# Four-layer attention and FFN kernel: bank roles, projection placement and entry of the third cross-attention

## The edit

In batches 0 to 2 the two banks of the values and the two of the projections, transposes and outputs swap with each group; the last batch keeps banks 4 and 5. A projection is two matmuls one behind the other, and the values of its step are made one step later. The 15 projections and 15 turns have lists of steps of their own, in the entry's order of tiles (queries tenth and eleventh). The output transposes run at the group's second step and not its third. In the entry ScalarE's root takes the scale 1/8 and the epsilon, the reciprocal moves behind the root, ScalarE casts the hi halves, VectorE copies the values and all queries, and the add of the six other row tiles moves to batch 0's first step; their norm goes two tiles at a time into steps 3, 6 and 9. The memset of the second query buffer moves into step 45. A "combine" is one VectorE scalar_tensor_tensor of 128 x 256 per row tile, and is itself unchanged.

```diff
         STEPS3 = NG * MC
-        OUT_AT = 2
+        OUT_AT = 1
+        REST_NORM = (3, 6, 9)
+        CLEAR_AT = 45
         REST_TURN = [5, 8, 11]
-        APART = 6
-
-        def beside(at):
-
-            return {q * APART + at: q for q in range(N3)}
-
-        FIRST_HALF, SECOND_HALF, SQUARES, POWER, PAIRS, TURN = (beside(at) for at in (0, 3, 4, 5, 12, 15))
-        assert max(TURN) < STEPS3 - 3
+        STARTS3 = [1, 7, 14, 19, 24, 31, 37, 43, 49, 55, 61, 67, 73, 79, 85]
+        TURNS3 = [17, 22, 29, 34, 42, 46, 50, 58, 63, 70, 76, 82, 88, 95, 99]
+        assert len(STARTS3) == len(TURNS3) == N3 and STEPS3 == 104
+        assert all(0 < at % MC < MC - 1 for at in STARTS3 + TURNS3)
+
+        def beside(first, at):
+
+            return {step + at: q for q, step in enumerate(first)}
+
+        PROJECT, SQUARES, POWER, PAIRS = (beside(STARTS3, at) for at in (0, 1, 2, 11))
+        TURN = beside(TURNS3, 0)
+
+        def sofar(table, s):
+            return sum(1 for at in table if at < s)
+
+        def value_banks(group):
+
+            return (4, 5) if group % 2 == 0 or group >= (B - 1) * NG else (6, 7)
+
+        def side_banks(group):
+            return (6, 7) if value_banks(group) == (4, 5) else (4, 5)
...
             def square(p):
-                query = ORDER[p] >= MC
-                act.wait_ge(l3_kv, QUERIES_AT + TB if query else p + 1)
+                act.wait_ge(l3_kv, QUERIES_AT + TB if ORDER[p] >= MC else p + 1)
                 need(act, l3_msd, p - PT + 1)
-                act.activation(l3_raw[p % PT][:, :], source(p)[:, 0:D], ACT.Square).then_inc(l3_kvd, 2 if query else 1)
-
-            def value(p):
-                act.activation(l3_v0[:, ORDER[p], :, :].rearrange("p h d -> p (h d)"), source(p)[:, D:2 * D], ACT.Copy)\
-                    .then_inc(l3_kvd, 1)
+                act.activation(l3_raw[p % PT][:, :], source(p)[:, 0:D], ACT.Square).then_inc(l3_kvd, 2)
             def root(p):
                 act.wait_ge(l3_msd, p + 1)
-                need(act, l3_hid, p - PT + 1)
-                act.activation(l3_rs[p % PT][:, :], l3_ms[p % PT][:, :], ACT.Sqrt).then_inc(l3_rsd, 1)
+                need(act, l3_nd, p - PT + 1)
+                act.activation(l3_rs[p % PT][:, :], l3_ms[p % PT][:, :], ACT.Sqrt, bias=rms_eps[:, 0:1], scale=1.0 / D3)\
+                    .then_inc(l3_rsd, 1)
...
-            def queries(p):
-                act.wait_ge(l3_init, 1)
-                act.wait_ge(l3_T, p + 1)
-                for n in range(HG):
-                    dst, src = query_part(ORDER[p], n)
-                    ins = act.activation(dst, src, ACT.Copy)
-                ins.then_inc(l3_qd, 1)
-
-            def turned(p):
-                if ORDER[p] < MC:
-                    keys(p)
-                elif ORDER[p] == MC:
-                    queries(p)
+            def high(p):
+                act.wait_ge(l3_nd, p + 1)
+                need(act, l3_T, p - 1)
+                hi, _, _, both = pair_parts(p)
+                act.activation(hi, both, ACT.Copy).then_inc(l3_hid, 1)
...
                 square(p)
-                if ORDER[p] < MC:
-                    value(p)
                 if p >= 1:
                     root(p - 1)
-                if p >= PT:
-                    turned(p - PT)
+                if p >= PT and ORDER[p - PT] < MC:
+                    keys(p - PT)
+                if p >= 1:
+                    high(p - 1)
             root(N3 - 1)
+            act.preload_act_table(ACT.Exp)
             for p in range(N3 - PT, N3):
-                turned(p)
-            act.preload_act_table(ACT.Exp)
+                if p == N3 - PT + 1:
+                    high(N3 - 1)
+                if ORDER[p] < MC:
+                    keys(p)
...
             def mean(p):
-                v.wait_ge(l3_kvd, 2 * p + (2 if ORDER[p] >= MC else 1))
+                v.wait_ge(l3_kvd, 2 * p + 2)
                 need(v, l3_rsd, p - PT + 1)
-                ms = l3_ms[p % PT][:, :]
-                dve_steps.then(v, v.tensor_reduce(ms, l3_heads(l3_raw[p % PT][:, :]), AX.X, ALU.add))
-                dve_steps.then(v, v.tensor_scalar(ms, ms, 1.0 / D3, RMS_EPS, ALU.mult, ALU.add))
-                v.reciprocal(ms, ms).then_inc(l3_msd, 1)
-
-            def pairs(p):
+                v.tensor_reduce(l3_ms[p % PT][:, :], l3_heads(l3_raw[p % PT][:, :]), AX.X, ALU.add).then_inc(l3_msd, 1)
+
+            def norm_rows(p):
+                rs = l3_rs[p % PT][:, :]
                 v.wait_ge(l3_rsd, p + 1)
+                dve_steps.then(v, v.reciprocal(rs, rs))
                 need(v, l3_pd, p - 1)
-                need(v, l3_T, p - 1)
-                hi, _, norm, both = pair_parts(p)
-                dve_steps.then(v, v.tensor_tensor(norm, l3_heads(source(p)[:, 0:D]),
-                                                  l3_rs[p % PT][:, :].unsqueeze(2).to_broadcast([P, H3, D3]), ALU.mult))
-                v.tensor_copy(hi, both).then_inc(l3_hid, 1)
-
+                _, _, norm, _ = pair_parts(p)
+                v.tensor_tensor(norm, l3_heads(source(p)[:, 0:D]), rs.unsqueeze(2).to_broadcast([P, H3, D3]), ALU.mult)\
+                    .then_inc(l3_nd, 1)
+
+            def value(p):
+                v.tensor_copy(l3_v0[:, ORDER[p], :, :], l3_heads(source(p)[:, D:2 * D]))
+
+            def queries(p, n):
+                if p == QUERIES_AT and n == 0:
+                    v.wait_ge(l3_init, 1)
+                if n == 0:
+                    v.wait_ge(l3_T, p + 1)
+                dst, src = query_part(ORDER[p], n)
+                ins = v.tensor_copy(dst, src)
+                if n == HG - 1:
+                    ins.then_inc(l3_qd, 1)
+
+            early = N3 - QUERIES_AT - PT + 1
             for p in range(N3):
                 mean(p)
                 if p >= 1:
-                    pairs(p - 1)
-                if p == COMBINE_AT + 1:
+                    norm_rows(p - 1)
+                if ORDER[p] < MC:
+                    value(p)
+                if p == COMBINE_AT:
                     combine(v, 0, TB)
                     v.wait_ge(x_upd, X_AT[5] + TB)
                     rows_stats(v, 0, TB)
-                if p == NORM_AT + 1:
-                    rows_norm(v, 0, 0, TB)
-                if p == REST_AT + 1:
-                    combine(v, TB, NT)
-            pairs(N3 - 1)
-            last = QUERIES_AT + 1
-            v.wait_ge(l3_init, 1)
-            v.wait_ge(l3_T, last + 1)
+                if p == NORM_AT:
+                    v.wait_ge(ln_rstd, LN_K + 1)
+                    rows_norm(v, 0, TB)
+                if p >= N3 - early:
+                    queries(QUERIES_AT, p - N3 + early)
+            norm_rows(N3 - 1)
+            for n in range(early, HG):
+                queries(QUERIES_AT, n)
             for n in range(HG):
-                dst, src = query_part(ORDER[last], n)
-                ins = v.tensor_copy(dst, src)
-            ins.then_inc(l3_qd, 1)
+                queries(QUERIES_AT + 1, n)
...
@@ -2158,26 +2183,20 @@
                     z = min(a + 64, ML)
                     pool_steps.then(g, g.memset(l3_vs[n][a:z, MC - 1, :, D3:D3 + 1], 1.0))
-            low(0)
             g.wait_ge(s_yland, 16 * TILES2)
             gather_rows(g, 0, TB)
-            low(1)
-            gather_rows(g, TB, TB + 2)
-            low(2)
-            gather_rows(g, TB + 2, TB + 4)
-            low(3)
-            gather_rows(g, TB + 4, NT)
-            rows_root(g, 0, 0, TB)
-            for p in range(PT, N3):
+            for p in range(N3):
                 low(p)
+                if TB + p < NT:
+                    gather_rows(g, TB + p, TB + p + 1)
+                if p == COMBINE_AT + 1:
+                    rows_root(g, 0, 0, TB)
                 if p == QUERIES_AT:
                     ones_at(0)
-            g.wait_ge(x_upd, X_AT[6])
+            g.wait_ge(l3_nd, N3)
+            g.tensor_copy(l3_vs[0][:, :, :, 0:D3], l3_v0[:, :, 0:HG, :]).then_inc(l3_vsd, 1)
             ones_at(1)
-            g.wait_ge(l3_kvd, 2 * N3)
-            g.tensor_copy(l3_vs[0][:, :, :, 0:D3], l3_v0[:, :, 0:HG, :]).then_inc(l3_vsd, 1)
             rows_root(g, 1, TB, NT)
-            g.memset(l3_qT[1][:, :, :, :].rearrange("p g h s -> p (g h s)").bitcast(F32), 0.0).then_inc(l3_init, 1)
         def first_tensor(pe):
...
+                    pe.wait_ge(l3_nd, p - PT + 1)
                 for c in range(DC):
                     mm = pe.matmul(source(p), l3_ct[t % PT][:, c, :], l3_wkv[:, c, :], start=(c == 0), stop=(c == DC - 1))
...
                 elif j == 0 and new is not None:
-                    g.wait_ge(l3_kvd, 2 * (new * N3 + MC))
+                    g.wait_ge(l3_kvd, 2 * (new * N3 + N3))
                     stage(new, 0, b * STEPS3 + n * MC)
                 if new is not None and s in POWER:
                     power(new, POWER[s])
+                if b == 0 and s == CLEAR_AT:
```

(132 more changed lines are left out.)

30 lines of the change are left out of this document (14 added, 16 removed).

## The computation

```python
def _L3_xattn_ref(x, context, Wq, Wk, Wv):
    q = x @ Wq.T                      # (b, 256, 256), 32 heads of 8
    k_raw = context @ Wk.T            # (b, 1601, 256)
    v_raw = context @ Wv.T
    ...
    kv = jnp.concatenate([k_raw, v_raw], axis=-1).reshape(b, m, NHEADS, HEAD_DIM, 2)
    k = kv[..., 0].transpose(0, 2, 1, 3)
    v = kv[..., 1].transpose(0, 2, 1, 3)
    q = _rmsnorm(q)                   # t * rsqrt(mean(t*t) + 1e-6)
    k = _rmsnorm(k)
    scores = jnp.einsum('bhnd,bhmd->bhnm', q, k) * HEAD_DIM ** (-0.5)
    attn = jax.nn.softmax(scores, axis=-1)
    out = jnp.einsum('bhnm,bhmd->bhnd', attn, v)
    return out.transpose(0, 2, 1, 3).reshape(b, n, NHEADS * HEAD_DIM)
...
    x = x + _L2_ffn_ref(_layernorm(x, axis=-1), ...)
    x = x + _L3_xattn_ref(_layernorm(x, axis=-1), ctx_2048, L3_xattn_Wq, L3_xattn_Wk, L3_xattn_Wv)
    x = x + _L3_ffn_ref(_layernorm(x, axis=-1), ...)
```

## Where the time went without the edit

| | before |
|---|---|
| median of 3 runs (lowest to highest) | 2675.55 us (2670.26 to 2677.84) |
| the profiled execution's own time | 2677.45 us |
| its span in the trace | 2675.6 us |
| mean granted TensorE clock | 0.969 |
| busy: PE, DVE, ACT, POOL | 92%, 65%, 55%, 51% |
| the chain that ended last: PE, DVE, issue, ACT | 71%, 11%, 8%, 7% |
| time in the trace at which batch 0's first exp starts | 2123.43 us |

### Profiler output for the unedited kernel

The page is one execution under the profiler, slowest core; times in us unless marked ns, Lnnn a source line. Parts: engine busy times, 40 slices in busy tenths (PEclk is TensorE's granted clock), DMA queues, the critical chain, the costliest instruction groups (busy, mean ns, idle before and its releaser), DMA issues.

```text
span 2675.6 us, 53778 instructions
## 1 busy us (share of the span) xinstructions
PE 2462.5 (92%) x19492; PEld 1720.7 (64%) x19554; DVE 1732.6 (65%) x3361; ACT 1483.6 (55%) x3292; POOL 1362.7 (51%) x933
## 2 busy tenths in 40 slices
PE   6889999979999999999999999999599798989886
PEld 4567777756777777777777777778355343444443
DVE  4346677557878777878777878777312855556446
ACT  2225454444555665555665555665112577777895
POOL 0015555434666766666666666657200675757400
PEclk8889999998999999999999999999699899999999
DMA  4212232230001000010000100003201100000100
GB/s 157 80 50 87 84 95 71 71 119 11 17 17 45 17 17 2 17 46 17 17 17 1 46 17 17 17 1 126 100 10 35 42 22 15 20 15 20 50 3 17
DMA packets 42466, 108.77 MB, mean 41 GB/s; under 512 B 5044, under 2 KB 26040, under 8 KB 37048
## 3 DMA queue, kind: packets, MB, share of 16 engines
q1 hardware_dynamic: 40424, 102.41, 11.3%
q0 software_dynamic: 768, 2.10, 0.2%
q10 hardware_dynamic: 1008, 0.79, 0.1%
HBM read 99.91 MB, written 4.98 MB: 39 GB/s over the span
## 4 chain that ended last, share of the span: by engine, by line
PE 71%; DVE 11%; issue 8%; ACT 7%; POOL 1%; DMA 1%; DVEq 0%; another core or an unknown queue 0%; SPq 0%; ACTq 0%; POOLq 0%
PE psum L1572 8%; PE psum L445 6%; PE psum L447 6%; PE psum L446 6%; ACT l_p L2287 5%; PE psum L1553 4%; PE psum L1483 4%; PE psum L1501 4%; PE psum L1498 3%; PE psum L1499 3%; PE psum L2402 3%; PE psum L2427 3%; PE psum L2440 3%; PE psum L1876 3%; PE psum L340 2%
## 5 line engine op out<-in xcount | busy, mean ns | idle before, releaser
L1212 POOL TENSOR_TENSOR xn<-xn,l_p 128x512 f32<-128x512 f32 (+1 forms) x400 | 629.4, 1573 | 182.7 <-ACT l_p L1254 166.9
L2287 ACT ACTIVATE l_p<-psum 128x1024 f32<-128x1024 f32 x416 | 395.4, 1036 | 99.3 <-PE psum L2427 97.7
L1340 DVE TENSOR_TENSOR l_plo<-l_p,l_phi 128x512 fp32r<-128x512 f32 (+1 forms) x464 | 407.9, 880 | 63.1 <-ACT l_p L1254 42.2
L1253 ACT ACTIVATE l_phi<-psum 128x512 fp32r<-128x512 f32 (+1 forms) x464 | 279.4, 602 | 221.6 <-PE psum L447 142.1
L1389 DVE TENSOR_REDUCE l_mx<-psum 128x1 f32<-128x512 f32 (+2 forms) x512 | 305.9, 617 | 38.9 <-PE psum L1553 38.4
L2264 POOL TENSOR_TENSOR l_rs<-l_ms,half_power 128x32 f32<-128x32 f32 x45 | 247.4, 5499 | 95.2 <-DVE l_ms L2311 95.2
L2440 PE MATMUL psum<-l_p,l_vs 64*32 64x256 f32 x6656 | 260.2, 378 | 25.4 <-issue 20.2
L1254 ACT ACTIVATE l_p<-psum 128x512 f32<-128x512 f32 (+1 forms) x464 | 281.5, 607 | 0.0
L1483 PE MATMUL psum<-l_m,l_ones 128*128 128x512 f32 (+1 forms) x464 | 233.3, 503 | 0.0
L1572 PE MATMUL psum<-l_w,l_ctx 128*128 128x256 f32 (+1 forms) x832 | 217.0, 383 | 8.9 <-ACT l_qa L1271 5.1
L1553 PE MATMUL psum<-l_kThi,l_qThi 128*128 128x512 f32 (+2 forms) x512 | 201.4, 432 | 4.5 <-DVE l_mx L1389 2.1
(11 more groups left out here) (391 smaller groups left out, 5170.5 us busy)
## 6 DMA issues: line engine op xcount, KB each, us to landing
w_stage<-in_L_w_dram SPq DMA_DIRECT2D x76, 384.0 KB, 3.1
l_w<-in_L_w_qkv_dram SPq DMA_DIRECT2D x16, 1024.0 KB, 4.9
l_ct<-in_ctx_tiles_dram SPq DMA_DIRECT2D x52, 128.0 KB, 2.1
c_T<-in_ctx_T_dram SPq DMA_DIRECT2D x4, 1601.0 KB
l_ctx<-in_ctx_T_dram SPq DMA_DIRECT2D x4, 1601.0 KB, 6.8
c_N<-in_ctx_dram SPq DMA_DIRECT2D x4, 1536.0 KB
s_wg<-in_L_gate_dram SPq DMA_DIRECT2D x4, 1024.0 KB, 12.0
s_wu<-in_L_up_dram SPq DMA_DIRECT2D x4, 1024.0 KB, 14.0
```

The costliest lines, as they stand in the source:

```text
L1212: g_.tensor_tensor(l2_acc[k][0:r, :], first[0:r, :], l2_p[c % 3][0:r, :], ALU.add)\
L1340: v.tensor_tensor(l2_plo[c % 3][0:r, :], l2_p[c % 3][0:r, :], l2_phi[c % 3][0:r, :].bitcast(F32), ALU.subtract)\
L2287: act.activation(l3_p[ring(odd, c)][:, :], psum[:, (c % 2) * 2 * BANK:(c % 2 + 1) * 2 * BANK], ACT.Exp, scale=float(D3) ** -0.5).then_inc( ...
```

## Measured

New time over old: 0.9896, so faster.

The changed kernel takes 2646.07 us (median of 4 runs, 2644.0 to 2650.77) beside 2674.59 us before (median of 4 runs, one more than the three above): 28.5 us less, a ratio of 0.9896, 95% interval 0.9878 to 0.9913. The forecast was 2637 us, range 2614 to 2664.

| stretch (us) | before | after | difference |
|---|---|---|---|
| first projection of the entry to first exp | 56.47 | 48.47 | -8.00 |
| batch 0, 104 steps | 133.53 | 129.35 | -4.18 |
| batch 1 | 131.08 | 122.43 | -8.65 |
| batch 2 | 131.08 | 122.36 | -8.72 |
| batch 3, nothing beside it, to its last exp's end | 98.98 | 101.12 | +2.14 |

A forecast was written before the change was run, and what follows sets the result against it. The prediction took TensorE to bound the steps and VectorE to carry the entry's chain. From 2675.6 us it took 30 us off for the steps and 9 for the entry: about 2637 us, range 2614 to 2664.

The forecast's parts named there:

- The entry: From the entry's VectorE chain leave the add of six row tiles, the mean's scaling and the hi casts: net 9 us less.
- The steps: Steps beside projections: whole projections 13 us, deferred values 13, seams 10, less 6 for new waits; 30 us less together.
- The bound: In steps beside projections TensorE, busy 103.06 of 114 us, sets the pace: 1.24 us per step, some 129 us per batch.
- That little would come back: The add lands while batch 0's steps wait for nothing on VectorE, so little of the entry's 9 us returns.
- Whole projections: Two halves together cost about 1.85 us, not 1.08 us twice: 0.3 us less for each of 45 tiles, 13 us.
- Deferred values: Next scores go first, so ScalarE starves once per tile instead of twice: 0.3 us for each, 13 us.
- The seams: At 24 seams first values skip the gather wait (0.90 us, half counted): 10 us; new waits for copies give 6 back.

## Looking back

### Why the forecast held, and which of its steps did not

The kernel got 28.5 us faster (2674.59 to 2646.07, ratio 0.9896, interval 0.9878 to 0.9913); 38 us had been forecast, with a range that held the time. The entry came out near its forecast. The steps gave 19.5 us and not 30: the gain at the seams had been put too low and what the change costs too low as well, and the two errors cancelled in part, which is luck. Two costs, in the last batch and of the clock, were put at nothing.

**The main cause.** A batch of 104 steps with projections beside it fell from 131.1 to 122.4 us because TensorE waits less: its idle time fell from 12.2 to 5.9 us, and it is 2.4 us less busy. The largest part is the swap of the bank pairs. A group's first values could start only when VectorE had gathered the group before from the same banks, and VectorE was behind with the copies, squares and pairs of the projections. With the swap alone taken out of the changed kernel a batch took 129.6 us and the whole kernel 2673.74 us, no faster than before (0.9999, interval 0.9990 to 1.0009); TensorE was as busy as with it (116.5 us) and idle 13.2 us. With swap and deferral of the values both taken out batch 2 took 133.2 us; from there the swap alone brings 7.3 us, the deferral alone 3.5 us, both 10.8 us, at the same clock in all four kernels. The swap's part is also read directly in the waits, without the deferral: 39.6 us ahead of the values in three batches became 8.8 us, and 8.0 us came ahead of the output transposes. The swap was not put on the kernel before by itself. There only 20.2 us of such waits stood in three batches, so part of its worth is waits that the rest of the change had made.

**The bound, said to be TensorE over the whole batch: only in part.** The forecast took TensorE for the bound of the whole batch from its busy share. In the last group of batch 2 of the changed kernel, where nothing is projected, ScalarE is busy 12.12 of 12.18 us, 0.94 us for each of 13 steps, and right behind a projection TensorE makes a step in 0.65 us. So ScalarE sets the pace between projections, some 98 us for 104 steps (an estimate, 0.94 x 104, and close to the 99.0 us of the last batch before), and what projections, turns and seams hold up comes on top: some 33 us before, some 24 us after. ScalarE's own idle time in batch 2 fell from 31.6 to 22.0 us.

**The entry, said to give 9 us: right in size.** From the first projection to the first exp it took 56.5 us before and 48.5 us after, and the new entry alone made the kernel 7.6 us faster (ratio 0.9972, interval 0.9961 to 0.9982). VectorE's add of six row tiles, the scaling of the means and the casts left it; what each is worth wasn't run by itself. That little would come back was right too: with the new entry alone batch 0 took 133.55 us beside 133.53.

**Whole projections, said to give 0.3 us for each of 45 tiles: right in size.** Four matmuls in a row take 1.98 us where two pairs took 1.08 and 1.12 us, 0.2 us less. With the halves in two neighbouring steps and no deferral batch 2 took 130.3 us, with whole projections and no deferral 125.9, so 4.4 us, 0.3 us for each of the 15 tiles. But this is against neighbouring halves; against halves three steps apart it wasn't run by itself.

**Deferred values, said to give 0.3 us for each tile: right in size.** Taken back alone they cost 3.6 us in batch 2, 0.24 us for each tile, and 5.0 us in batch 1, where a second stretch of low clock came with it. ScalarE's wait behind one projection grew from 1.05 to 1.48 us, by the 0.43 us of one step's values. In batch 2 TensorE was busy 119.0 us and idle 6.9 without the deferral, 116.5 and 5.9 with it.

**The seams: the step that failed, on both sides of the sum.** The forecast took 10 us in three batches for the wait for the gather and 6 us against it for new waits. The first was 0.90 us of idle time at one seam, times 24, halved because part was held to be hidden. The halving was the error: in the kernel before TensorE stood 20.2 us ahead of the first values of its groups in the three batches, at 20 of 24 seams, 1.0 us each (0.90 x 24 is 21.6). With the projections moved as here, the banks fixed and nothing deferred, the waits are up to 3.4 us and 39.6 us in all, and the swap is worth 22 us in the three batches (7.3 x 3). Against it stands more than 6 us. Making the two query tiles the tenth and eleventh puts their copies, 2.8 us of VectorE each, ahead of seams in the middle of the batch; put on the kernel before with the new entry, this alone made batches 1 and 2 longer by 4.2 and 3.0 us and took away the whole gain of the entry (ratio 1.0010, interval 1.0001 to 1.0020). In the changed kernel it is seen at step 78: the group's first values wait 2.06 us for the copies of the second query tile, and group 6 takes 18.7 us beside 15.2 before. With the turn of that tile two steps earlier the group took 15.7 us and the three batches 6.0 us less by the traces; the medians, 3.1 us apart, don't separate the two kernels.

**The account of batch 2, in us:** 131.08 before; +2.96 by the new order (134.04); -0.86 by whole projections, the new lists of steps and the earlier output together (133.18); -3.55 by the deferral (129.63); -7.27 by the swap (122.36). The second of these is small because it holds a loss: over it the waits ahead of the values in three batches grew from 25.9 to 39.6 us, 4.5 us a batch, which none of the three was shown to cause alone.

**What the forecast left out: the last batch and the clock.** The last batch has no projections and got 2.1 us longer, 98.98 to 101.12 us. With the output transposes back at the third step of a group it took 99.53 us, so 1.6 us come from the earlier output; the other 0.6 us lie in its first group (12.1 us before, 12.9 in that run), for a reason that wasn't isolated. And in the kernel before the granted clock was 1.00 in all of batches 1 and 2, while in the changed kernel it fell once in each batch at the seam at step 78; in batch 2 that made one projection 1.55 us longer.

**Batch 0 gained only 4.2 us**, 4.5 us less than batch 2, and the trace of the changed kernel says where. Its first group, 17.7 us beside 14.6 in batch 2, has the granted clock at 0.50 for its first 6.8 us (5.2 us before). Its second, 17.3 beside 14.9, has a wait of 0.98 us for a normed row tile and one of 1.20 us for the gather. Its fifth, 15.1 beside 13.7, has a wait of 1.55 us, because VectorE was late with its copies while GpSimd cleared the second query buffer: a tensor_scalar and the copies behind it ended only with that memset, which the change moved to step 45 from the end of GpSimd's work for the entry (lines below); with the new entry alone the same memset at step 45 made batch 0 no longer. In the kernel before, batch 0 had only 2.4 us over batch 2, all in its first two groups. No run put the memset elsewhere.

**The clock.** At the seam at step 78 TensorE was idle for 2.06 us, and in the next 3.6 us the granted clock was 0.53, close to the lower of its two levels, 1.2 GHz of 2.4; a projection took 3.53 us and not 1.98. With the wait cut to 0.93 us it took 1.88 us. The Trainium skill, in "TensorE: Matmul & The Clock Gate", section "What's actually happening", says that "the default state is throttled, and activity releases the throttle"; the trace agrees in that the lower clock stands behind an idle stretch. But a wait of 2.0 us in group 2 of batch 2 was followed by a projection of 1.98 us, and the same wait in batch 1 of the kernel with the earlier turn by a clock of 0.91 over the group, so an idle stretch of this length doesn't always bring it.

### What to carry to other kernels

Where one engine drains the banks that another fills group after group, price the wait at the seam from the sum over all seams of the trace, and don't halve it without a reason: it grows with whatever else the draining engine has queued, and a second set of banks removed it here (7.3 us of a 131 us batch). When a swap of buffers replaces one wait by waits for every other user of the banks, look at which long operation of theirs ends last before each seam; moving one turn by two steps took 3 us off a group. A reorder that frees the end of a loop can cost more in its middle: the queries moved forward took 1.0 us off the last group and put 5.2 us on the seventh. A busy share above 90% doesn't show that an engine sets the pace: look at a stretch where it has less to do.

### What the runs showed of the hardware

A VectorE tensor_scalar on 128 x 32 elements, 0.18 us as a rule, took 2.33 us in the entry of the kernel before. It was under way while GpSimd ran an elementwise operation and a memset, and ended when the memset did:

```profile
2105.25 1.16 POOL L2152 TENSOR_TENSOR l_pairs<-l_sq,l_pairs 128x512 f16<-128x512 f32 x1 [1.24 <-DVE l_pairs L2116]
2105.53 2.33 DVE L2106 TENSOR_SCALAR l_ms<-l_ms 128x32 f32<-128x32 f32 x1
2106.34 1.49 POOL L2155 MEMSET l_vs<- 128x1664 f32 x1
```

The neighbouring reciprocals took 0.35 us each throughout. A memset alone is enough, as batch 0 of the changed kernel shows, where GpSimd runs nothing else:

```profile
2183.23 3.52 POOL L2296 MEMSET l_qT<- 128x4096 f32 x1
2183.56 0.43 DVE L2330 TENSOR_TENSOR l_sq<-l_raw 128x256 f32<-128x256 f32 x1
...
2184.47 2.30 DVE L2332 TENSOR_SCALAR l_ms<-l_ms 128x32 f32<-128x32 f32 x1
2184.57 2.20 DVE L2353 COPY l_kT<-psum 128x1024 f16<-128x1024 f16 x1
...
2185.39 1.39 DVE L2366 COPY l_o<-psum 128x256 f32<-128x256 f32 x1
...
2187.02 0.67 PE L2492 MATMUL psum<-l_p,l_vs 64*32 64x256 f32 x16 [1.55 <-ACT l_p L2307]
```

The tensor_scalar and the two copies behind it, 0.18, 0.69 and 0.42 us as a rule, all end within 0.05 us of the memset's end; the tensor_tensor ahead of them, inside the memset too, took its usual 0.43 us. Whether the copies were held themselves or only stood behind the tensor_scalar isn't shown, nor is what the two engines share. In the entry of the kernel before twelve VectorE operations, tensor_scalars, casts and combines, took at least 1.3 times the median of their kind, 11.4 us more in all, each beside work of GpSimd; in the entry of the changed kernel none did. Not all of this lay on the chain that sets the entry's length, so how much of its 8 us it explains stays open. Swap and deferral, which both act on the order of TensorE's work, turned out to add up in batch 2 (3.55 and 7.27 us alone, 10.82 us together), which was not expected either.
